# A recommender tower on one core: another order around every tile's third unit, and gathers with fewer interruptions

## The edit

The ones column of `tt` is filled by VectorE instead of GpSimd, and GpSimd fills row 96 of `zx` before the gathers instead of among them. The two multiplies that spread the mixing weights are made chunk by chunk of 192 columns. In iterations 2, 6 and 10 (`ahead`) every engine takes, behind the pairs' shuffle of the iteration, the expansion and the normalisation of the next unit and the pairs of its own; iterations 3, 7 and 11 (`behind`) leave these out. The scaling and merging of the weights in iteration 2 stand later. The end of tile 1's tower (`top2`, `relu2`, `top3`, `y_copy`) stands at other places of the last two iterations. The bias products, in 16 bits and nine rows, stay on PE as before.

```diff
--- before.py
+++ after.py
@@ -195,6 +195,7 @@
         ld_rel, ld_first, ld_a, ld_b, ld_x, ld_w1, ld_w2, ld_dt, ld_bs, cleared = (
             sem(n) for n in ("ld_rel", "ld_first", "ld_a", "ld_b", "ld_x", "ld_w1", "ld_w2", "ld_dt",
                               "ld_bs", "cleared"))
+        ones_set = sem("ones_set")
         ld_wl = [sem(f"ld_wl{h}") for h in range(2)]
         ld_wr = sem("ld_wr")
         dense_done, dense_ready, h1_added = sem("dense_done"), sem("dense_ready"), sem("h1_added")
@@ -321,9 +322,9 @@
 
             pool.memset(zx[:, :], 0.0).then_inc(cleared, 1)
             pool.wait_ge(cleared, 1)
+            pool.memset(zx[96:97, :], 1.0).then_inc(cleared, 1)
+            pool.wait_ge(cleared, 2)
             pool.memset(mx[:, :, :], 0.0).then_inc(cleared, 1)
-            pool.wait_ge(cleared, 2)
-            pool.memset(tt[:, :, PR + 1], 1.0).then_inc(cleared, 1)
             pool.wait_ge(cleared, 3)
             pool.wait_ge(idx_ready, 1)
             for u in range(NU):
@@ -332,8 +333,6 @@
                     pool.indirect_dma_start(emb[:, k, :], None, table,
                                             bass.IndirectOffsetOnAxis(ap=idx[:, k:k + 1], axis=0)
                                             ).then_inc(gathered[u], 16)
-                if u == 0:
-                    pool.memset(zx[96:97, :], 1.0).then_inc(cleared, 1)
 
 
         @block.tensor
@@ -406,7 +405,7 @@
                 pe.wait_ge(t_ready, 2 * u + 2)
                 if u == 0:
                     pe.wait_ge(setup_a, AS["xt"])
-                    pe.wait_ge(cleared, 3)
+                    pe.wait_ge(ones_set, 1)
                     pe.wait_ge(dense_ready, KH)
                 if u:
                     pe.wait_ge(z_ready, u)
@@ -448,7 +447,7 @@
                     pe.wait_ge(zx_ready, UPT * (t + 1))
                     if t == 0:
                         pe.wait_ge(setup_a, AS["wx"])
-                        pe.wait_ge(cleared, 4)
+                        pe.wait_ge(cleared, 3)
                     pe.matmul(po[:, :], zx[:, t * TILE:(t + 1) * TILE], mw[:, g, :], start=False, stop=True
                               ).then_inc(o_done, 1)
 
@@ -590,18 +589,25 @@
             for i in range(-2, NU + 1):
                 t, k = i // UPT - 1, i % UPT
                 inner = 0 <= t < NT - 2
-                if 0 < i < NU:
+                ahead = k == 2 and 0 < i < NU - 2
+                behind = k == 3 and 0 < i < NU - 1
+                if 0 < i < NU and not behind:
                     expand_bias(i)
                     expand(i)
+                if i == NU - 1:
+                    top3(NT - 3)
                 if i == NU - 2:
                     flat_linear(NT - 2, 4)
-                if 0 <= i - 1 < NU:
+                if 0 <= i - 1 < NU and not behind:
                     gram(i - 1)
                 if i == 0:
                     zx_weights(1)
                     zx_weights(2)
                 if i == 1:
                     zx_weights(3)
+                if i == NU - 2:
+                    top2(NT - 3, 2)
+                    top2(NT - 3, 3)
                 if 0 <= i + 1 < NU:
                     contract(i + 1)
                 if i == -1:
@@ -610,12 +616,16 @@
                     expand(0)
                 if 0 <= t and k == 1:
                     flat_linear(t, 2)
-                if 0 < t and k == 2:
+                if t == 1 and k == 2:
                     top2(t - 1, 2)
                     top2(t - 1, 3)
-                if inner and k == 2:
+                if ahead:
                     shuffle(i - 1)
-                    z_transposes(t)
+                    if 0 <= t:
+                        z_transposes(t)
+                    expand_bias(i + 1)
+                    expand(i + 1)
+                    gram(i)
                 if inner and k == 3:
                     top1(t, 0)
                 if i == NU - 1:
@@ -627,7 +637,7 @@
                 if i == NU:
                     top1(NT - 2, 2)
                     top1(NT - 2, 3)
-                if 0 <= i - 1 < NU and not (inner and k == 2):
+                if 0 <= i - 1 < NU and not ahead:
                     shuffle(i - 1)
                 if 0 <= t and k == 1:
                     flat_linear(t, 3)
@@ -864,12 +876,7 @@
                     x_sums_copy()
                     squares(0, 0)
                     squares(0, 1)
-                if i == 2:
-                    scale_merged(0)
-                    scale_merged(1)
-                    scale_merged(2)
-                    scale_merged(3)
-                if 0 <= i + 2 < NU:
+                if 0 <= i + 2 < NU and not ahead:
                     embt_copy(i + 2)
                 if i == -1:
                     std_y(0)
@@ -881,10 +888,24 @@
                     zx_copy(i - 1)
                 if 0 < t and k == 0:
                     relu1_tile(t - 1)
-                if 0 < t and k == 2:
+                if i == NU - 2:
+                    relu2(NT - 3)
+                if ahead:
+                    squares(i + 1, 0)
+                    squares(i + 1, 1)
+                    zq_base(i)
+                    std_y(i + 1)
+                    embt_copy(i + 2)
+                if t == 1 and k == 2:
                     relu2(t - 1)
+                if i == 2:
+                    scale_merged(0)
+                    scale_merged(1)
                 if 0 <= i + 2 < NU:
                     std_rows(i + 2)
+                if i == 2:
+                    scale_merged(2)
+                    scale_merged(3)
                 if i == -2:
                     x_affine()
                     dense_copy(2)
@@ -1011,6 +1032,9 @@
                 dve.tensor_tensor(idx[:, :], rel[:, :, :, :].rearrange("p t c s -> p (t c s)"),
                                   first[:, :, :, :].rearrange("p t c s -> p (t c s)"), ALU.add).then_inc(idx_ready, 1)
 
+            def ones_column():
+                dve.memset(tt[:, :, PR + 1], 1.0).then_inc(ones_set, 1)
+
             def centre_ws():
 
                 dve.wait_ge(ld_a, 16)
@@ -1027,7 +1051,9 @@
                                                wm[:, :].unsqueeze(2).broadcast_to([P, NCH, PR]), ALU.subtract))
 
             def spread_wsi():
-                done("sel0", spread(CHUNKS[0]))
+                for c in CHUNKS[0]:
+                    last = spread([c])
+                done("sel0", last)
 
             def spread(chunks):
                 c = slice(chunks[0], chunks[-1] + 1)
@@ -1037,7 +1063,9 @@
                     .broadcast_to([P, len(chunks), SW, PR]), ALU.mult)
 
             def spread_wsi_rest():
-                done("sel", spread(range(CHUNKS[1][0], NCH)))
+                for c in range(CHUNKS[1][0], NCH):
+                    last = spread([c])
+                done("sel", last)
 
             def g_blocks():
                 dve.wait_ge(setup_pe, PES["g"])
@@ -1161,6 +1189,7 @@
                                   dsum[:, :, t * TILE:(t + 1) * TILE], ALU.add).then_inc(h1_added, 1)
 
             row_numbers()
+            ones_column()
             centre_ws()
             centre_wsi()
             g_blocks()
@@ -1174,27 +1203,36 @@
             last_scale()
             for i in range(-2, NU + 1):
                 t, k = i // UPT - 1, i % UPT
-                if 0 < t and k == 3:
+                ahead = k == 2 and 0 < i < NU - 2
+                behind = k == 3 and 0 < i < NU - 1
+                if t == 1 and k == 3:
                     y_copy(t - 1)
                 if i == NU - 1:
                     normalise(NT - 2)
-                if 0 < i < NU:
+                    y_copy(NT - 3)
+                if 0 < i < NU and not behind:
                     var_y(i, 0)
                     var_y(i, 1)
                 if i == -1:
                     var_y(0, 0)
                     var_y(0, 1)
-                if 0 <= i - 1 < NU:
+                if 0 <= i - 1 < NU and not behind:
                     zq_merge(i - 1)
                 if 0 <= t < NT - 2 and k == 2:
                     normalise(t)
-                if 0 < i < NU:
+                if 0 < i < NU and not behind:
                     scale_y(i, 0)
                     scale_y(i, 1)
                 if i == NU - 2:
                     stats(NT - 2)
-                if i == 2:
-                    merge_weights()
+                if ahead:
+                    if 0 <= t:
+                        znt_scale(t)
+                    var_y(i + 1, 0)
+                    var_y(i + 1, 1)
+                    zq_merge(i)
+                    scale_y(i + 1, 0)
+                    scale_y(i + 1, 1)
                 if 0 <= i + 2 < NU:
                     products(i + 2)
                 if i == -1:
@@ -1202,6 +1240,8 @@
                     scale_y(0, 1)
                 if 0 <= i + 2 < NU:
                     scale_rows(i + 2)
+                if i == 2:
+                    merge_weights()
                 if i == -2:
                     spread_wsi_rest()
```

(2 more changed lines are left out.)

## The computation

```python
e = stack([tbl_f[ids[:, f]] for f in range(26)], axis=1)        # 512 x 26 x 64
x = layer_norm(dense_t @ Wd.T, gd, bd)                          # 512 x 128
y = layer_norm(einsum('bnd,ed->bne', e, Ws), gs, bs)
y = layer_norm(einsum('bne,pn->bep', y, Wsi), gsi, bsi)         # 512 x 128 x 32
T = concatenate([x[:, None, :], swapaxes(y, 1, 2)], axis=1)     # 512 x 33 x 128
Z = einsum('bnd,bmd->bnm', T, T)
z = layer_norm(Z[:, TRIL_I, TRIL_J] @ Wl.T, gl, bl) * mask      # 384 of 512 columns kept
h = concatenate([z, dense_t], axis=1)
h = maximum(h @ W_top1 + b_top1, 0)
h = maximum(h @ W_top2 + b_top2, 0)
return h @ W_top3                                               # 512 x 1
```

## Baseline

| | before |
|---|---|
| time, median of 3 runs (lowest to highest) | 176.78 us (176.78 to 176.9) |
| time of the profiled execution | 176.79 us |
| its span | 175.0 us |
| PE busy | 149.6 us (85%) |
| PE weight load busy | 101.5 us (58%) |
| DVE busy | 113.9 us (65%) |
| ACT busy | 70.0 us (40%) |
| POOL busy | 105.2 us (60%), of it 101.9 us in the 104 gathers |
| share of POOL and of PE in the chain that ended last | 56% and 20% |

### Profiler output for the unedited kernel

How to read it: one execution, slowest core, us unless ns; L and a number is a source line. 1 busy time by engine, 2 the same in 40 slices (tenths; PEclk the granted TensorE clock), 3 DMA queues, 4 the chain that set the end, 5 groups by cost and what they waited for, 6 DMA issues and landing times.

```text
span 175.0 us, 5306 instructions
## 1 busy us (share of the span) xinstructions
PE 149.6 (85%) x2211; PEld 101.5 (58%) x2211; DVE 113.9 (65%) x267; ACT 70.0 (40%) x188; POOL 105.2 (60%) x112
## 2 busy tenths in 40 slices
PE   0496899989953998998789899988998999699995
PEld 0372562555643567565568567565975757384693
DVE  0787391798658678668696857585887568651411
ACT  2101655224487346335234526245335336632231
POOL 6778787777777777777777777777777400000000
PEclk9999699999995699999999999999999999999999
DMA  5966665573311345211111111111111100000000
GB/s 161 327 181 202 206 196 133 131 185 76 89 23 36 82 93 164 66 33 23 33 25 31 25 32 27 29 30 28 29 25 31 23 4 4 4 0 6 0 0 0
DMA packets 6965, 12.21 MB, mean 70 GB/s; under 512 B 2445, under 2 KB 2701, under 8 KB 6718
## 3 DMA queue, kind: packets, MB, share of 16 engines
q1 hardware_dynamic: 3470, 8.41, 16.0%
q0 software_dynamic: 3328, 3.41, 10.8%
q10 hardware_dynamic: 144, 0.05, 0.1%
HBM read 11.87 MB, written 0.00 MB: 68 GB/s over the span
## 4 chain that ended last, share of the span: by engine, by line
POOL 56%; PE 20%; issue 18%; ACT 2%; DVE 2%; DMA 1%; POOLq 1%
POOL emb L332 54%; PE po L446 4%; PE ph L508 2%; PE ph L483 2%; PE pv L401 2%; DMA emb<-table,idx 1%; PE pw L379 1%; PE pg L418 1%; PE po L452 1%; PE pg L433 1%; PE ph L519 1%; PE pq L359 1%; PE pw L495 1%; POOLq L91 1%; POOL tt L326 1%
## 5 line engine op out<-in xcount | busy, mean ns | idle before, releaser
L332 POOL DMA_INDIRECT emb<-table,idx x104 | 101.9, 980 | 32.1 <-issue 31.2
L932 DVE TENSOR_REDUCE vary<-sq 128x16 f32<-128x512 f32 x32 | 20.4, 678 | 12.0 <-ACT sq L704 11.9
L379 PE MATMUL pw<-sel,emb 128*128 128x192 f32 (+4 forms) x128 | 21.7, 312 | 2.0 <-DVE emb L924 1.9
L359 PE MATMUL pq<-g,embt 128*128 128x128 f32 x104 | 16.7, 303 | 7.2 <-ACT embt L687 7.0
L704 ACT ACTIVATE sq<-pv 128x512 f32<-128x512 f32 x32 | 17.3, 591 | 11.7 <-PE pv L401 11.7
L379 PEld LDWEIGHTS pw<-sel,emb 128*128 128x128 f32 x128 | 19.1, 190 | 4.6 <-DVE emb L924 3.3
L942 DVE TENSOR_TENSOR tt<-pv,invy 128x512 f32<-128x512 f32 x32 | 20.6, 686 | 0.6
L359 PEld LDWEIGHTS pq<-g,embt 128*128 128x128 f32 x104 | 14.4, 207 | 10.8 <-ACT embt L687 8.8
L912 DVE TENSOR_TENSOR prod<-pq,emb 128x384 f32<-128x384 f32 (+1 forms) x16 | 9.5, 591 | 16.5 <-PE pq L359 16.5
L418 PEld LDWEIGHTS pg<-tt 128*32 128x32 f32 x1024 | 11.6, 109 | 12.6 <-issue 12.0
L692 ACT ACTIVATE std<-var,a_sb 128x6 f32<-128x6 f32 (+1 forms) x16 | 4.8, 300 | 34.1 <-DVE var L916 34.1
(11 more groups left out here) (154 smaller groups left out, 203.7 us busy)
## 6 DMA issues: line engine op xcount, KB each, us to landing
wl<-wlt SPq DMA_DIRECT2D x8, 256.0 KB, 2.9
emb<-table,idx POOLq DMA_INDIRECT x104, 2.5
mw<-wlt SPq DMA_DIRECT2D x4, 256.0 KB, 3.8
wb<-wlt SPq DMA_DIRECT2D x3, 256.0 KB, 3.5
w1s<-w SPq DMA_DIRECT2D x3, 256.0 KB, 2.8
b_sb<-pack_b SPq DMA_DIRECT2D x1, 648.5 KB, 6.4
dts<-denset SPq DMA_DIRECT2D x1, 512.0 KB, 5.2
w1s<-w SPq DMA_DIRECT2D x1, 512.0 KB, 7.3
```

What stands on the lines that cost most here:

```text
L332: pool.indirect_dma_start(emb[:, k, :], None, table, bass.IndirectOffsetOnAxis(ap=idx[:, k:k + 1], axis=0)).then_inc(gathered[u], 16)
L359: mm = pe.matmul(pq[:, c * P:(c + 1) * P], embt[u % 2][:, c * P:(c + 1) * P], g2[:, :], start=True, stop=True)
L379: mm = pe.matmul(pw[(t * UPT + mm_) % 2][:, (lo - UR * mm_) * PR:(hi - UR * mm_) * PR], lhs, sel[:, c, lo - b0:hi - b0, :].rearrange("p j ...
L932: dve.tensor_reduce(vary[u % 2][:, s * UR:(s + 1) * UR], sq[:, s, :].rearrange("p (b q) -> p b q", q=PR), AX.X, ALU.add).then_inc(vary_rea ...
```

## Forecast, written ahead of the run

The prediction took GpSimd's back-to-back gathers as the limit up to the last landing, with TensorE nearly as full, then a TensorE tail. It summed 176.8 - 2.0 + 0.5 - 1.2 = 174.1 us, 80% between 172.5 and 175.9.

## Measured

Change in run time: +6.2%.

The changed kernel takes 188.15 us (median of four runs, 186.38 to 191.29) against 176.78 us: 1.0625 times the time before, 95% interval 1.0533 to 1.0717, or about 11 us more. Some runs of these kernels took some microseconds longer, most of them at a lower granted clock; the ratios leave them out, the medians and ranges do not, and the profiled executions of the kernel with idle multiplications and of the last experiment are of that kind.

What follows compares the result with a forecast made beforehand.

Steps and rivals of the forecast that it cites:

- earlier gathers: GpSimd's queue, shortened at three places in the setup and gathers: the last gather lands 2.0 us sooner.
- the end of the kernel: Tail, tile 1: earlier ReLU, and the small product beside the last unit's expansion, where TensorE waits: 1.2 us less.
- the term of 0.5 us: TensorE in every tile's third unit: new order fills its waits, so only 0.5 of the gathers' 2.0 us is lost.
- The rival: Early expansion delays unit i+2's row scaling; TensorE waits 1.3 us more per tile, about 177.5 us; slower overall given 0.11.
- the earlier first gather: Start of GpSimd's queue: the 1.06 us ones-column fill leaves, but row numbers come at about 3.3 us; 0.5 us counted.
- the row fill: GpSimd's 0.52 us fill of one zx row moves ahead of the gathers; the gap it made cost 0.4 us.
- the second chunked multiply: VectorE's 1.95 us multiply, in chunks, lets the gather at 22.78 us in earlier: 1.1 of 1.54 us gained.
- behind the last landing: After the last gather's transfer: a tail of 43 us, nearly all TensorE.

Runs made afterwards that it cites:

- the last experiment: Changed kernel with unit i+2's transposes, their copy, quadratic form and row scaling put ahead of unit i+1's early normalisation in the queues: 181.71 us, 1.025 of the kernel before.

## Afterwards

### Why the prediction was wrong

The prediction summed 2.0 us from earlier gathers, 1.2 us from the end of the kernel and a loss of 0.5 us because TensorE would not quite keep up, and came to 174.1 us. The kernel took 188.15. The main cause is the block that iterations 2, 6 and 10 now do ahead, the expansion and normalisation of unit i+1 and the pairs of unit i: it leaves TensorE waiting for the rows of unit i+2, and the clock falls behind the waits. With that block alone put back and all else left as changed, the kernel takes 174.18 us; with that block alone added to the kernel before, 192.4 us.

**The failed step: "The new order fills its waits in every tile's third unit ... so I let it lose only 0.5 of the 2.0."** The new order makes waits, and the term of 0.5 us measured 14.0 us (188.15 less 174.18). In the old order the 2.2 us of expansion and pairs stood between a unit's quadratic form and its contraction, just while VectorE and ScalarE scaled that unit's rows, which takes 2.8 us before and after, and the contraction waited 0.68 us in iteration 6. The change takes this work ahead of the transposes, so nothing is left there and the contraction waits 2.80 us. Further up, the early expansion waits 1.04 us for PSUM banks that the scaling of the unit before still reads, and the quadratic form waits 1.24 instead of 0.69 us for a copy that now stands behind the expansion's squares and root on ScalarE. These three come to 3.7 us more of waiting; TensorE's idle time in the stretch that holds this iteration rose by 3.6 us. Over the three such stretches (from the start of unit 3's transposes to that of unit 5's, unit 7's to 9's and unit 11's to 13's) it is idle for 9.1 us more and its matmuls are busy for 5.5 us more, 14.7 us in all. With the row scaling of units 4, 8 and 12 left out, so that their contraction waits for none, the kernel takes 176.2 us: nearly 12 us hang on that wait, what the clock gives back included.

The same sentence counted on the row scaling of unit 4 going ahead of half of the weight merging. With the block put back this gains 3.5 us in units 3 to 5 and loses 3.4 in units 5 to 7, where TensorE now waits 2.09 us for the merged pairs: the merging stands in the next unit's way instead.

**The clock was not in the sum.** The profile of before had the sign of it: two slices with a granted clock of 0.5 and 0.6 right where TensorE waited 3.07 us.

```profile
55.54 2.07 PE L359 MATMUL pq<-g,embt 128*128 128x128 f32 x8 [3.07 <-ACT embt L687]
```

Each of the three stretches after shows a lower mean clock: 0.69, 0.86 and 0.96 in place of 0.81, 1.00 and 1.00. In iteration 6 the expansion's four matmuls took 1.91 us instead of 1.02, near the ratio of the two levels, 1.2 and 2.4 GHz. With idle matmuls put into the waits, no dependence removed, the clock held, the kernel took 182.5 us, and the three stretches together took 5.8 us less: some 5 to 6 us were the clock's. The Trainium skill, page "TensorE: Matmul & The Clock Gate", section "What's actually happening", says that the array's clock is throttled by default and that activity releases it; the run with idle matmuls agrees, as the clock held behind slice 5 and the time fell.

**The rival named part of the mechanism and mis-sized it.** It said that the early expansion puts its squares, variance and scale in front of the next rows' scaling on VectorE and ScalarE, at 1.3 us a tile, for 177.5 us. Measured are 4.7, 5.8 and 4.2 us a tile. On ScalarE the copy does stand behind the squares; on VectorE, in iteration 6, the row scaling starts 0.04 us behind the quadratic form, before and after. The rival left out that the work taken ahead had been covering something, and the clock. With the rows' steps moved back in front of the early expansion's normalisation on TensorE, VectorE and ScalarE, the kernel took 181.7 us, so the order is worth 6.4 us; the expansion missing from behind the quadratic form is left in the rest. With the expansion early but the pairs taken an iteration later, in the contraction's wait, the kernel took 189.2 us and gained nothing clear: that wait fell from 2.80 to 1.76 us and the one ahead of the quadratic form rose from 1.24 to 2.25.

**The gathers: size right, partly by luck, meaning wrong.** The last gather starts 2.2 us earlier (2.0 forecast): 0.1 us from the earlier first gather instead of 0.5; 0.4 from the row fill, as forecast; 1.0 from the second chunked multiply instead of 1.1, where one gather of 2.48 us became two of 1.34 and 1.04 beside a usual 0.94; and 0.5, not forecast, from two gathers beside the first chunked multiply. The 1.0 us is no fixed price. Where the second multiply was left whole, the gathers beside it lost 1.5 us in the kernel before and 0.7 in the kernel before with the block alone; in the six kernels with the chunks they lost 0.1 to 1.0 us. The last gather of those six starts at 135.1 us in the mean, 1.8 us earlier than in the two others.

The transfer that lands at 131.95 us, which the prediction called the last, is unit 14's. Unit 15's last gather starts at 137.02 us, and its transposes at 140.53 us wait for nothing. So the 43 us "behind the last landing" were not all tail, and TensorE was already nearly the limit: with the block put back, GpSimd has 4% of the chain that ended last instead of 56%, and all the rest of the change together brings 1.9 us, not 2.7. That this kernel's 174.18 us lies beside the forecast of 174.1 bears out nothing of it: the kernel before took 176.12 us beside that run, not 176.8.

**The end of the kernel: nearly right.** From the start of unit 15's transposes to the end it takes 33.6 us instead of 34.5, 0.9 us less where 1.2 were forecast, and the wait for the ReLU is gone.

What stays open: how the 14.7 us divide exactly between serial chains and lost cover. The 12 us of the run without the row scaling, the 6.4 us of the order and the 5 to 6 us of the clock overlap, since the clock follows both. Open is also why the kernels with the block scatter more (186.4 to 191.3 us).

### What to carry to other kernels

Before moving work ahead in a software pipeline, ask what it covered where it stood: here 2.2 us of matmuls hid most of a row scaling of 2.8 us, and moving them cost up to 5.8 us a tile. Read the time from one step to the next that depends on it through other engines, and check that the busiest engine keeps that much work in between; filling another gap of the same chain only moves the wait. When TensorE is nearly full, price new idle time at more than its length, as the clock may fall behind it.

### What the runs showed of the hardware

A wait can cost twice. Idle multiplications, 22 in each of three iterations, made the kernel some 5 us faster although they compute nothing. The same showed in the setup, unlooked for. In four of the eight traces, that of the kernel before among them, TensorE waited 1.1 to 1.7 us for the rows of unit 0, and from the start of unit 0's transposes to the start of unit 1's it then took 12.3 to 12.6 us. In the four others, that of the changed kernel among them, it waited 0.4 us at most and took 10.8 to 10.9. The four matmuls behind unit 0's quadratic form show it, first before, then after:

```profile
19.61 3.10 PE L553 MATMUL pg<-dts,w1s 128*128 128x512 f32 x4
```

```profile
18.17 1.88 PE L552 MATMUL pg<-dts,w1s 128*128 128x512 f32 x4
```

So 0.9 us at unit 0 became 2.7 us at unit 1, and 1.2 us of that came from these four. It is not the change alone that decides it: two of the four slower setups are those of the kernels with the block put back and with the idle multiplications, which have the changed setup. Unit 3's transposes start at 45.1 and 45.2 us there, and at 44.3 in the kernel before. In the four other kernels with the changed setup they start at 41.1 to 42.3 us, the changed kernel's included, so its lead of 3.1 us at unit 3 is not a sure one.

A gather can also be held up by VectorE. One multiply of 1.95 us stretched the gather beside it from 0.94 to 2.48 us, and this gather ended 0.83 us behind the multiply. In the kernel before with the block alone, the same multiply ran to 25.06 us; a gather that started at 24.32 us took 1.56 us and ended 0.82 us behind it, while one that had started 0.1 us ahead of the multiply took 1.01 us. Chunks helped, but not always: in the kernel with the rows' steps in front, the nine chunks ran from 22.14 to 24.64 us, and a gather that started at 23.61 us took 1.85 us, again to 0.82 us behind the last of them. So what a gather loses depends on where in the multiplies it starts. The Trainium skill, page "SBUF — State Buffer", section "Who interferes with whom", counts an instruction of VectorE with two SBUF inputs as one that contends with GpSimd's reads. The traces agree in that these gathers were held until 0.8 us behind the multiply; which port was at work no run here shows.
